# Weight splits, means and softplus steps take other places in an audio tower's loop

## The chip, the cores and the metric

The kernel runs on one core of a Trainium2 chip. The core has five engines with instruction streams of their own: TensorE (PE; its weight loads are shown as PEld), VectorE (DVE), ScalarE (ACT), GpSimd (POOL) and SyncE (SP, which issues the DMAs here). The engines meet only at semaphores. The metric is the device time of one execution in microseconds; lower is better, and a median over several runs is given.

## The reference

The input x has 64 sequences of 256 samples with 128 features, all in fp32. Three stages follow each other; cut to what matters:

```python
patches = x[:, windows_of_16_samples_every_8, :]        # 31 patches per sequence
y = einsum(patches, W) + b; h = layernorm(y) * gamma + beta   # 192 wide

# state-space block on layernorm(h), added to h
xn = layernorm(...) * ln_w + ln_b
z, xBC, dt_raw = split(xn @ W_in)
xBC = silu(causal_conv_4_taps(xBC) + conv_b)
dt = softplus(dt_raw + dt_bias); decay = exp(-dt * exp(A_log))
state = state * decay + dt * x * B; y = state @ C       # over the 31 tokens
g = (y + D * x) * silu(z); g = rmsnorm(g) * rms_w
h = h + (g @ W_out + x_in)

# mixture of 3 experts on layernorm(h): one expert for each sequence,
# chosen by softmax(mean over tokens @ Wg.T)
out = h + score * (gelu(hn @ W1[e] + b1[e]) @ W2[e] + b2[e])
```

## The kernel before, in words

**Two stages.** Stage one runs embedding and state-space block and writes the rows to an internal tensor `hid`; along the way it loads and prepares the expert weights. Stage two chooses the experts, gathers rows and runs the feed-forward layers. The change lies in stage one.

**Bodies.** The 64 sequences are worked on in 8 groups of 8. Each engine has a function `body(g)` that holds its work of one turn, written out by hand in the order in which the engine is to do it. In turn g the engines work on four groups at once: group g is embedded, group g-1 is normalized, projected and convolved, group g-2 is mixed and gated, and group g-3 gets its output rows. Turns 0 to 10 are needed. Each engine writes out the first and the last turns and runs the middle ones (3 or 4 to 6) in a hardware loop. A group is held in two halves (j = 0 and 1) of 4 sequences, 124 tokens each.

**Exact products.** TensorE multiplies in a rounded fp32 form. So each fp32 operand is split into a high part, which ScalarE makes by a copy into that form, and a low part, which is the operand less its high part. The expert weights come in 6 pieces. For piece i SP loads `w1raw` and `w2raw`, ScalarE makes the high parts in turn i+2, and GpSimd makes the low parts with the two subtractions of `split_experts(i)` (L851 of 97x768 elements and L854 of 128x576). SP loads the next piece when both are done.

**What DVE does in a turn.** After the mixing of group g-2 (`mixing_a`, `mixing_b`) come the first half's embedding (`embedding(g, 0, step)`, four steps that depend on each other: L1085, L1087, L1089, and L1092 behind the small L689), the low part of the normalized input (`low_x`, L1158), the gating, and then the convolution of group g-1: `convolve(g-1, i)` for four chunks of 128 channels, three multiply-adds each (L1245). Behind each of them stands one step of the softplus of group g-1: `softplus(q, n)`, n from 0 to 14, each on 12 numbers per partition, each waiting for the one before. Step 12 (L1226) makes `dt`; steps 13 and 14 (L1230, L1233) make `dtA`. The last three softplus steps stand between the steps of the second half's embedding (`embedding(g, 1, step)`). Then `average(g-3)` (L1163) copies the token means of group g-3 out of PSUM, and `norm_a(g, 1)` (L1099) follows.

**The way to the next turn.** GpSimd waits for `dt` and makes `dteye` (L899); then it waits for the statistics of the second embedding (L1092) and makes a root of them (`root_a(g, 1)`, L808 and L809); then it waits for ScalarE's `dec` (L1018, the exponential of `dtA`, which follows the last `silu` of the convolution and a load of the activation table) and makes `deceye` (L907). TensorE's next turn begins with `prepare`: L1466 waits, among others, for the means copied at L1163, and L1473 behind it multiplies with `deceye`. TensorE's turn ends with `emit` (L1521, L1526) and `turn_x` (L1385). DVE's next turn begins with the scaled second half (`statistics_b`), for which GpSimd's `scale` (L817, L818) stands behind `deceye`.

**GpSimd's turn.** `scale` and `root_b` of the second half, a root for the rms norm (L863), half of the mix product (L869), `skip_factors(g-1, 1)` (L843 to L845), the roots for the output rows (L882, L883), the first half's `root_a`, `scale`, `root_b` and `skip_factors(g, 0)`, then `split_experts(g-2)` in turns 2 to 6 (the sixth piece is split in turn 8), then `dteye`, `root_a(g, 1)` and `deceye`.

Of the kernel before, what the change touches and what calls it, by code (L numbers as in the profile page):

```python
# [67 lines left out]
def audio_tower(nc, x, tok_W, tok_b, tok_gamma, tok_beta, ln_w, ln_b, W_in, conv_w, conv_b, dt_bias,  # L68
# [9 lines left out]
    NG = NSEQ // (2 * SB)  # L78
# [17 lines left out]
    CH = NC + 1  # L96
# [8 lines left out]
    with ctx:  # L105
# [252 lines left out]
        PIECES = 2 * NE  # L358
# [332 lines left out]
        def live(g):  # L691

            return not isinstance(g, int) or 0 <= g < NG
# [83 lines left out]
        def _(pool):  # L777
# [79 lines left out]
            def body(g):  # L857
                if live(g - 1):
                    scale(g - 1, 1)
                    root_b(g - 1, 1)  # L860
                if live(g - 3):
                    pool.wait_ge(v_o, OV * (g - 3) + OV_MS)
                    gp.tensor_tensor(rrms[:, :], msq[:, :], neg_half[0:T, :], ALU.pow).then_inc(p_o, 1)  # L863
                if live(g - 2):

                    u = g - 2
                    pool.wait_ge(v_mix, 4 * u + 3)
                    need(pool, t_y, 2 * u)
                    gp.tensor_tensor(  # L869
                        mix[:, 1, :, :].rearrange("p h (n q) -> p h n q", q=SB),  # L870
                        score[:, 1, :].rearrange("p (n q) -> p n q", q=SB).unsqueeze(1)
                        .broadcast_to((T, H, NP, SB)),
                        prod[:, H:2 * H, :].unsqueeze(3).broadcast_to((T, H, NP, SB)),
                        ALU.mult).then_inc(p_mix, 1)
                if live(g - 1):
                    skip_factors(g - 1, 1)
                if live(g - 3):
                    u = g - 3
                    st = Steps(pool, p_o, PO, u)
                    st.n = PO_RR  # L880
                    pool.wait_ge(v_o, OV * u + OV_STAT)
                    st.then(gp.tensor_tensor(var2[:, :], mv2[:, :, 1], eps[0:T, :], ALU.add))  # L882
                    st.did(gp.tensor_tensor(hrow[:, :, DM + 1], var2[:, :], neg_half[0:T, :], ALU.pow))  # L883
                if live(g):
                    root_a(g, 0)
                    scale(g, 0)
                    root_b(g, 0)
                    skip_factors(g, 0)

                if not isinstance(g, int) or 2 <= g < NG - 1:  # L890
                    split_experts(g - 2)
                elif g == NG:
                    split_experts(PIECES - 1)
                if live(g - 1):
                    q = g - 1
                    st = Steps(pool, p_dt, 2, q)
                    pool.wait_ge(v_sp, SP * q + SP_DT)
                    need(pool, v_mix, 4 * (q - 1) + 3)
                    st.did(gp.tensor_tensor(dteye[:, :, :],  # L899
                                            eye[:, :].unsqueeze(1).broadcast_to((T, 2 * H, NP)),  # L900
                                            dt[:, :].unsqueeze(2).broadcast_to((T, 2 * H, NP)), ALU.mult))
                if live(g):
                    root_a(g, 1)
                if live(g - 1):
                    pool.wait_ge(a_dt, 3 * q + 3)
                    need(pool, t_sd, 4 * (q - 1) + 2)
                    st.did(gp.tensor_tensor(deceye[:, :, :],  # L907
                                            eye[:, :].unsqueeze(1).broadcast_to((T, 2 * H, NP)),
                                            dec[:, :].unsqueeze(2).broadcast_to((T, 2 * H, NP)), ALU.mult))
# [129 lines left out]
        def _(dve):  # L1039
# [192 lines left out]
                else:  # L1232
                    st.did(ve.tensor_scalar(dtA[:, :, :], dtA[:, :, :], DECAY_MAX / RATE_UNIT, None, ALU.min))  # L1233

            def convolve(q, i):

                st = Steps(dve, v_cv, 3 * CH, q)
                st.n = 3 * i
                a = acc[:, i, :].rearrange("p (j t) -> p j t", t=T)
                p = taps[:, i, :].rearrange("p (j t) -> p j t", t=T)  # L1240
                dve.wait_ge(a_cv, 2 * CH * q + 2 * (i + 1))
                for back in (1, 2, 3):
                    if back > 1:
                        st.settle()
                    st.did(ve.scalar_tensor_tensor(  # L1245
                        a[:, :, back * SB:T], p[:, :, 0:T - back * SB], cw[:, i, TAPS - 1 - back:TAPS - back],
                        a[:, :, back * SB:T], ALU.mult, ALU.add))
                    softplus(q, 3 * i + back - 1)

            def mean_square(u):  # L1250

# [39 lines left out]
            def body(g):  # L1291
                if live(g - 1):
                    statistics_b(g - 1, 1, 0)
                if live(g - 3):
                    mean_square(g - 3)
                if live(g - 1):
                    statistics_b(g - 1, 1, 1)
                if live(g - 2):
                    mixing_a(g - 2)
                if live(g - 1):  # L1300
                    norm_b(g - 1, 1)
                if live(g - 2):
                    mixing_b(g - 2)
                if live(g):
                    low(2 * g + 1, 1)
                for step in range(4):
                    if live(g - 3):
                        mixed_rows(g - 3, step)
                    if live(g):
                        embedding(g, 0, step)  # L1310
                if live(g - 1):
                    low_x(g - 1)
                if live(g - 2):
                    gating_y(g - 2)
                if live(g - 1):
                    step_sizes(g - 1)
                if live(g - 3):
                    normed_rows(g - 3)
                if live(g + 1):
                    low(2 * g + 2, 0)  # L1320
                if live(g):
                    norm_a(g, 0)
                if live(g - 1):
                    convolve(g - 1, 0)
                if live(g):
                    statistics_b(g, 0, 0)
                if live(g - 2):
                    gating_z(g - 2)
                if live(g):
                    statistics_b(g, 0, 1)  # L1330
                if live(g - 1):
                    convolve(g - 1, 1)
                if live(g):
                    norm_b(g, 0)
                if live(g - 1):
                    convolve(g - 1, 2)
                    convolve(g - 1, 3)
                for step in range(4):
                    if live(g - 1) and 3 * CH + step < SP:
                        softplus(g - 1, 3 * CH + step)  # L1340
                    if live(g):
                        embedding(g, 1, step)
                if live(g - 3):
                    average(g - 3)
                if live(g):
                    norm_a(g, 1)

# [253 lines left out]
```

## Time and profile before

| | |
|---|---|
| median of 3 runs | 417.58 us (417.3 to 418.44) |
| span of the profiled execution, first to last instruction | 415.6 us |
| busy share of the span: PE, DVE, POOL, ACT | 80%, 63%, 46%, 42% |
| mean granted TensorE clock, as a share of 2.4 GHz | 0.849 |

Only the span of the profiled execution is known, not its whole device time; the median lies 1.98 us above the span. Stage one takes roughly the first 302 us of the span, stage two the rest. In the rows below, each instruction is given with its start and duration in microseconds, and in brackets the idle time of its engine just before it with what ended it.

### The profile page before, as it was taken

What the parts mean: (1) busy time and instruction counts of PE and PEld (TensorE: products, weight loads), DVE (VectorE), ACT (ScalarE), POOL (GpSimd) and SP (SyncE); (2) the same over time, 40 slices, a digit from 0 to 9 for tenths busy, and PEclk for the clock granted to TensorE, in tenths of its full rate; (3) what the DMA queues carried; (4) which work ended last, traced back from release to release, by engine and by line L of the source; (5) the groups of instructions that cost most, each with busy time, mean ns of one, the idle gap of its engine ahead of it and who ended that gap; (6) DMA issues with size and microseconds to landing.
All of it is one profiled execution on the core that took longest, in us unless ns stands there. A gap on an engine that the chain in (4) does not pass through costs nothing.

```text
span 415.6 us, 8178 instructions
## 1 busy us (share of the span) xinstructions
PE 334.2 (80%) x2236; PEld 313.9 (76%) x2237; DVE 260.9 (63%) x776; ACT 173.1 (42%) x373; POOL 192.6 (46%) x353
## 2 busy tenths in 40 slices
PE   3829879969979969969979979963308999899991
PEld 3829769959969959959969959953208988888981
DVE  0634678877977977977976877162514655566542
ACT  1611575644653653654553736210004444344430
POOL 2005354554654653663663481131055466666543
PEclk9968998978979979979969955556557999999998
DMA  8633050050050050040020000000011111111100
GB/s 227 150 103 101 3 164 3 6 160 1 25 159 5 24 158 4 21 158 4 20 58 7 20 4 24 0 9 11 18 46 29 30 38 35 34 31 30 26 16 22
DMA packets 16617, 20.62 MB, mean 50 GB/s; under 512 B 7047, under 2 KB 12821, under 8 KB 16397
## 3 DMA queue, kind: packets, MB, share of 16 engines
q1 hardware_dynamic: 12556, 17.15, 13.9%
q0 software_dynamic: 4032, 3.12, 3.2%
q8 instruction: 14, 0.23, 0.2%
q14 instruction: 15, 0.11, 0.1%
HBM read 16.83 MB, written 3.25 MB: 48 GB/s over the span
## 4 chain that ended last, share of the span: by engine, by line
PE 39%; DVE 17%; issue 14%; POOL 12%; DMA 9%; SPq 5%; ACT 2%; POOLq 1%; DVEq 1%; ACTq 0%
PE bank L1403 8%; DMA hid<-hrow 5%; DVE acc L1245 5%; PE bank L613 4%; PE bank L1401 3%; PE bank L1455 3%; PE bank L643 3%; PE bank L1473 3%; PE bank L1494 2%; POOL rows L426 2%; SPq L716 2%; DMA rows<-hid,idg 2%; PE bank L1480 2%; PE bank L1430 2%; POOL rs L833 2%
## 5 line engine op out<-in xcount | busy, mean ns | idle before, releaser
L1403 PE MATMUL bank<-WT,xTh 128*124 128x384 f32 x256 | 87.4, 396 | 0.1
L1401 PE MATMUL bank<-WT,xTl 128*124 128x192 f32 x240 | 65.4, 273 | 0.0
L1245 DVE SCALAR_TENSOR_TENSOR acc<-taps,cw,acc 128x240 f32<-128x240 f32 (+2 forms) x96 | 52.4, 545 | 5.9 <-ACT acc L980 5.9
L1403 PEld LDWEIGHTS bank<-WT,xTh 128*124 128x124 f32 x256 | 53.6, 209 | 0.3 <-issue 0.3
L1401 PEld LDWEIGHTS bank<-WT,xTl 128*124 128x124 f32 x240 | 50.8, 212 | 0.0
L643 PE MATMUL bank<-W2s,hTh 128*124 x108 | 34.2, 365 | 6.9 <-DVE hTl L577 6.7
L1455 PE MATMUL bank<-xnh,WIh 96*128 96x248 f32 x112 | 33.3, 298 | 0.0
L1455 PE MATMUL bank<-xnl,WIh 96*128 96x248 f32 x112 | 33.0, 295 | 0.0
L1455 PE MATMUL bank<-xnh,WIl 96*128 96x248 f32 x112 | 33.0, 295 | 0.0
L426 POOL DMA_INDIRECT rows<-hid,idg x18 | 25.8, 1432 | 12.3 <-issue 12.3
L437 POOL DMA_INDIRECT out<-res,ids x18 | 24.6, 1366 | 13.6 <-issue 13.6
L472 ACT ACTIVATE hTh<-bank 128x372 fp32r<-128x372 f32 x36 | 15.3, 478 | 33.7 <-PE bank L656 33.7
L613 PE MATMUL bank<-W1h,bTh 96*124 x72 | 28.0, 389 | 0.4 <-issue 0.4
L643 PEld LDWEIGHTS bank<-W2s,hTh 128*124 128x124 f32 x108 | 19.9, 185 | 10.4 <-issue 10.2
L1385 PE MATMUL bank<-ident,xraw 128*128 128x128 f32 x128 | 19.0, 295 | 9.1 <-DVE xTl L1065 9.1
L457 ACT ACTIVATE hg<-bank 124x384 f32<-124x384 f32 x36 | 17.7, 490 | 20.0 <-PE bank L613 20.0
L567 DVE TENSOR_SCALAR bb<-rows 124x192 f32<-124x192 f32 x18 | 8.5, 472 | 27.3 <-DMA rows<-hid,idg 27.2
L613 PE MATMUL bank<-W1h,bTl 96*124 x72 | 25.0, 347 | 0.0
L613 PE MATMUL bank<-W1l,bTh 96*124 x72 | 24.9, 346 | 0.0
L636 PE MATMUL bank<-W2s,hTl 128*124 x108 | 24.6, 255 | 0.0
L1385 PEld LDWEIGHTS bank<-ident,xraw 128*128 128x128 f32 x128 | 15.8, 155 | 10.8 <-DMA xraw<-in_x 7.9
L1455 PEld LDWEIGHTS bank<-xnl,WIh 96*128 96x128 f32 x112 | 23.2, 207 | 0.0
(194 smaller groups left out, 888.2 us busy)
## 6 DMA issues: line engine op xcount, KB each, us to landing
xraw<-in_x SPq DMA_DIRECT2D x16, 512.0 KB, 5.3
w1raw<-in_L_ffn_W SPq DMA_DIRECT2D x6, 288.0 KB
w2raw<-in_L_ffn_W SPq DMA_DIRECT2D x6, 288.0 KB, 3.5
wtraw<-in_L_tok_W SPq DMA_DIRECT2D x2, 768.0 KB, 7.0
hid<-hrow SPq DMA_DIRECT2D x16, 94.0 KB
wiraw<-in_L_attn_W_in SPq DMA_DIRECT2D x1, 676.5 KB, 11.4
CT<-BC SPq DMA_DIRECT2D x8, 62.0 KB, 4.0
woraw<-in_L_attn_W_out SPq DMA_DIRECT2D x1, 288.0 KB
```

Source lines behind the costliest of these rows:

```text
L426: gp.indirect_dma_start(out=rows[:, p, :], out_offset=None, in_=hid, in_offset=bass.IndirectOffsetOnAxis(ap=idg[:, p:p + 1], axis=0), boun ...
L437: gp.indirect_dma_start(out=out_rows, out_offset=bass.IndirectOffsetOnAxis(ap=ids[:, p:p + 1], axis=0), in_=res[:, p, :], in_offset=None, ...
L457: ac.activation(hg[:, par, f * FH:(f + 1) * FH], eU[f][0:T, 0:FH], ACT.Gelu)\
L472: ac.activation(hTh[:, p, f * HT:(f + 1) * HT], eH[f][:, 0:HT], ACT.Copy)\
L613: last = te.matmul(eU[f][0:T, 0:FH], a[0:k, par, c * T:(c + 1) * T], b[0:k, w], start=(n == 0), stop=(n == 5))
L636: te.matmul(eD[p][0:T, DM:2 * DM], hTl[:, p, c * T:(c + 1) * T], W2s[:, ds(e_down * FC + c, 1), 0:DM].rearrange("p a d -> p (a d)"), start ...
L643: last = te.matmul(eD[p][0:T, 0:2 * DM], hTh[:, p, c * T:(c + 1) * T], W2s[:, ds(e_down * FC + c, 1), :].rearrange("p a d -> p (a d)"), st ...
L1245: st.did(ve.scalar_tensor_tensor(a[:, :, back * SB:T], p[:, :, 0:T - back * SB], cw[:, i, TAPS - 1 - back:TAPS - back], a[:, :, back * SB: ...
L1385: last = te.transpose(bT[h][:, r * 128:(r + 1) * 128], xraw[:, j, (4 * h + r) * F:(4 * h + r + 1) * F], ident[:, :])
L1401: te.matmul(bE[0:T, DM:2 * DM], lo[:, t % ST, w], WT[:, t, 0:DM], start=False, stop=False, skip_group_check=True)
L1403: last = te.matmul(bE[0:T, 0:2 * DM], hi[:, t % ST, w], WT[:, t, :], start=(t == 0), stop=(t == PL - 1), skip_group_check=True)
L1455: last = te.matmul(bIn[i][:, 0:T2], w[:, c, col:col + 128], a[:, c, :], start=(n == 0), stop=(n == 5))
```

## The change

Three functions are rewritten in order. On GpSimd, `split_experts(g-2)` now stands behind `skip_factors(g-1, 1)`, in turns 2 to 7 (the sixth piece in turn 7). On DVE, `average(g-3)` stands ahead of the second half's embedding, and the 15 softplus steps start ahead of the first convolution chunk and end inside the last one, so that none is left between the embedding's steps.

```diff
@@ GpSimd's body
                 if live(g - 1):
                     skip_factors(g - 1, 1)
+                if piece(g - 2):
+                    split_experts(g - 2)
                 if live(g - 3):
...
                     root_b(g, 0)
                     skip_factors(g, 0)
 
-                if not isinstance(g, int) or 2 <= g < NG - 1:
-                    split_experts(g - 2)
-                elif g == NG:
-                    split_experts(PIECES - 1)
                 if live(g - 1):
@@ VectorE's convolve
-            def convolve(q, i):
+            def convolve(q, i, step):
...
-                    softplus(q, 3 * i + back - 1)
+                    if step + back - 1 < SP:
+                        softplus(q, step + back - 1)
@@ VectorE's body
                 if live(g - 1):
-                    convolve(g - 1, 0)
+                    softplus(g - 1, 0)
+                    convolve(g - 1, 0, 1)
                 if live(g):
                     statistics_b(g, 0, 0)
+                if live(g - 1):
+                    softplus(g - 1, 4)
                 if live(g - 2):
                     gating_z(g - 2)
+                if live(g - 1):
+                    softplus(g - 1, 5)
                 if live(g):
                     statistics_b(g, 0, 1)
                 if live(g - 1):
-                    convolve(g - 1, 1)
+                    softplus(g - 1, 6)
+                    convolve(g - 1, 1, 7)
                 if live(g):
                     norm_b(g, 0)
                 if live(g - 1):
-                    convolve(g - 1, 2)
-                    convolve(g - 1, 3)
+                    softplus(g - 1, 10)
+                    convolve(g - 1, 2, 11)
+                    convolve(g - 1, 3, 14)
+                if live(g - 3):
+                    average(g - 3)
                 for step in range(4):
-                    if live(g - 1) and 3 * CH + step < SP:
-                        softplus(g - 1, 3 * CH + step)
                     if live(g):
                         embedding(g, 1, step)
-                if live(g - 3):
-                    average(g - 3)
                 if live(g):
                     norm_a(g, 1)
```

On GpSimd, in turn 2 (the first with a split), this stood behind the mix product and ahead of `dteye` before; between the two parts lie the first half's root and scale:

```order
L869 TENSOR_TENSOR mix<-score,prod 124x744
L843 TENSOR_TENSOR rs<-rs,ones 124x1
L844 TENSOR_TENSOR rs<-rs,mv 124x1
L845 TENSOR_TENSOR rs<-rs,minus_one 124x1
L808 TENSOR_TENSOR rs<-mv,eps 124x1
...
L845 TENSOR_TENSOR rs<-rs,minus_one 124x1
L851 TENSOR_TENSOR W1l<-w1raw,W1h 97x768
L854 TENSOR_TENSOR W2s<-w2raw,W2s 128x3x192
L899 TENSOR_TENSOR dteye<-eye,dt 124x372
```

The same place of the same engine in the changed kernel:

```order
L869 TENSOR_TENSOR mix<-score,prod 124x744
L843 TENSOR_TENSOR rs<-rs,ones 124x1
L844 TENSOR_TENSOR rs<-rs,mv 124x1
L845 TENSOR_TENSOR rs<-rs,minus_one 124x1
L851 TENSOR_TENSOR W1l<-w1raw,W1h 97x768
L854 TENSOR_TENSOR W2s<-w2raw,W2s 128x3x192
L808 TENSOR_TENSOR rs<-mv,eps 124x1
...
L845 TENSOR_TENSOR rs<-rs,minus_one 124x1
L897 TENSOR_TENSOR dteye<-eye,dt 124x372
```

The two subtractions moved from just ahead of `dteye` to just behind the mix product and its small followers.

On DVE, in turn 3, this stood from the last multiply-add of the convolution to the start of the first norm of the second half before:

```order
L1245 SCALAR_TENSOR_TENSOR acc<-taps,cw,acc 128x2x112
L1222 TENSOR_SCALAR dtw<-dtv 124x12
L1226 SCALAR_TENSOR_TENSOR dt<-dtw 124x12
L1085 TENSOR_TENSOR emb<-bank,tokb 124x192
L1230 TENSOR_TENSOR dtA<-dt,rate 124x12
L1087 TENSOR_TENSOR emb<-bank,emb 124x192
L1233 TENSOR_SCALAR dtA<-dtA 124x12
L1089 BN_STATS st<-emb 124x6
L689 TENSOR_TENSOR idle<-idle 1x1
L1092 BN_AGGR mv<-st 124x2
L1163 COPY means<-bank 96x2x8
L1099 TENSOR_SCALAR h<-emb,mv,rs 124x192
```

In the changed kernel, from the step that makes `dt` on (L1224, L1228 and L1231 are the former L1226, L1230 and L1233; L1243 is the multiply-add, L1161 the copy of the means):

```order
L1224 SCALAR_TENSOR_TENSOR dt<-dtw 124x12
L1243 SCALAR_TENSOR_TENSOR acc<-taps,cw,acc 128x2x112
L1228 TENSOR_TENSOR dtA<-dt,rate 124x12
L1243 SCALAR_TENSOR_TENSOR acc<-taps,cw,acc 128x2x120
L1231 TENSOR_SCALAR dtA<-dtA 124x12
L1243 SCALAR_TENSOR_TENSOR acc<-taps,cw,acc 128x2x116
L1243 SCALAR_TENSOR_TENSOR acc<-taps,cw,acc 128x2x112
L1161 COPY means<-bank 96x2x8
L1083 TENSOR_TENSOR emb<-bank,tokb 124x192
L1085 TENSOR_TENSOR emb<-bank,emb 124x192
L1087 BN_STATS st<-emb 124x6
L689 TENSOR_TENSOR idle<-idle 1x1
```

The step that makes `dt` moved ahead of four multiply-adds, and the copy of the means ahead of the four steps of the embedding.

## Rows read from the trace of the kernel before

**Rows 1.** Timeline of PE, from turn 5's prepare to turn 6's.

```profile
151.04 1.60 PE L1473 MATMUL bank<-deceye,same 124*124 124x372 f32 x2 [1.01 <-POOL deceye L907]
...
176.86 1.07 PE L1385 MATMUL bank<-ident,xraw 128*128 128x128 f32 x8
180.05 0.69 PE L1466 MATMUL bank<-CT,BC 64*124 64x124 f32 x4 [2.12 <-DVE means L1163]
181.75 0.97 PE L1473 MATMUL bank<-deceye,same 124*124 124x372 f32 x1 [1.00 <-POOL deceye L907]
```

**Rows 2.** Timeline of POOL in turn 5, from the split on.

```profile
172.62 1.83 POOL L851 TENSOR_TENSOR W1l<-w1raw,W1h 97x768 f32 x1
174.42 1.56 POOL L854 TENSOR_TENSOR W2s<-w2raw,W2s 128x576 f32 x1
178.17 0.81 POOL L899 TENSOR_TENSOR dteye<-eye,dt 124x372 f32<-124x372 f32 x1 [2.19 <-DVE dt L1226]
180.02 0.19 POOL L808 TENSOR_TENSOR rs<-mv,eps 124x1 f32<-124x1 f32 x1 [1.04 <-DVE mv L1092]
...
180.81 0.80 POOL L907 TENSOR_TENSOR deceye<-eye,dec 124x372 f32<-124x372 f32 x1
```

**Rows 3.** Timeline of ACT in turn 5: the exponential that deceye needs.

```profile
179.56 0.21 ACT L1018 ACTIVATE dec<-dtA 124x12 f32<-124x12 f32 x1
```

**Rows 4.** Timeline of DVE in turn 5, from the first half's norm on.

```profile
171.86 0.38 DVE L1121 TENSOR_SCALAR xc<-h,mv,rs 124x192 f32<-124x192 f32 x1 [0.52 <-POOL rs L833]
...
172.65 2.06 DVE L1245 SCALAR_TENSOR_TENSOR acc<-taps,cw,acc 128x232 f32<-128x232 f32 x1
174.63 1.36 DVE L1218 SCALAR_TENSOR_TENSOR dtw<-dtw 124x12 f32<-124x12 f32 x1
...
178.27 0.73 DVE L1230 TENSOR_TENSOR dtA<-dt,rate 124x12 f32<-124x12 f32 x1
...
179.78 0.16 DVE L1092 BATCH_NORM_AGGREGATE mv<-st 124x2 f32<-124x6 f32 x1
```

**Rows 5.** Timeline of DVE in turn 7, which has no split: the same stretch.

```profile
232.18 0.38 DVE L1121 TENSOR_SCALAR xc<-h,mv,rs 124x192 f32<-124x192 f32 x1 [0.51 <-POOL rs L833]
...
232.97 0.46 DVE L1245 SCALAR_TENSOR_TENSOR acc<-taps,cw,acc 128x232 f32<-128x232 f32 x1
...
237.33 0.16 DVE L1092 BATCH_NORM_AGGREGATE mv<-st 124x2 f32<-124x6 f32 x1
```

**Rows 6.** The line of the split: count; ns min/median/max; first and last start.

```profile
L851 POOL TENSOR_TENSOR W1l<-w1raw,W1h x6: 1804/1828/1831, 80.9 to 247.3; 97x768 f32 x4, 97x768 fp32r<-97x768 f32 x2
```

**Rows 7.** Timeline of POOL and DVE in turn 5, behind the mix product.

```profile
161.91 0.20 POOL L882 TENSOR_TENSOR var<-mv,eps 124x2 f32<-124x2 f32 x1 [3.87 <-DVE hrow L1278]
...
160.16 0.36 DVE L1085 TENSOR_TENSOR emb<-bank,tokb 124x192 f32<-124x192 f32 x1 [2.21 <-PE bank L1403]
...
161.22 0.14 DVE L689 TENSOR_TENSOR idle<-idle 1x1 f32<-1x1 f32 x1
...
162.35 0.67 DVE L1158 TENSOR_TENSOR xnl<-xnf,xnh 96x496 fp32r<-96x496 f32 x1 [0.32 <-ACT xnh L959]
```

**Rows 8.** Timeline of POOL and DVE in turn 8: statistics beside a long POOL instruction.

```profile
243.46 2.03 POOL L869 TENSOR_TENSOR mix<-score,prod 124x744 f32<-124x744 f32 x1
...
244.81 0.62 DVE L1272 BATCH_NORM_STATS2 st<-hrow 124x6 f32<-124x192 f32 x2
```

**Rows 9.** Windows: length, busy (count) by engine, granted clock, DMA share, GB/s.

```profile
150.00:151.00 1.00, 0.03 (x1) 0.00 (x0) 0.75 (x1) 0.46 (x1) 0.90 (x2) 0.68 0.87 315
...
157.00:158.00 1.00, 1.00 (x9) 1.00 (x8) 0.95 (x3) 0.00 (x0) 0.92 (x4) 0.90 0.00 0
...
239.00:240.00 1.00, 0.78 (x2) 0.49 (x3) 0.29 (x1) 0.00 (x0) 0.76 (x2) 0.55 0.00 0
...
254.00:258.00 4.00, 4.00 (x20) 4.00 (x20) 4.00 (x14) 3.29 (x7) 0.00 (x0) 0.50 0.07 19
```

**Rows 10.** Timeline of PE at the start of turn 8.

```profile
239.22 1.60 PE L1473 MATMUL bank<-deceye,same 124*124 124x372 f32 x2 [0.67 <-POOL deceye L907]
```

## The prediction

> **What bounds the kernel now.** The busy shares come first and decide little: TensorE is busy for most of the span, but not in one piece. So I read the timeline of one turn of the loop, TensorE first. In turn 5 it starts on `deceye` at 151.04, in turn 6 at 181.75, so a turn takes 30.71 us [rows 1]. From 151.04 it works almost without a break until `turn_x` ends at 177.93. Then it waits 2.12 us until the means are copied, runs L1466, and waits 1.00 us more for `deceye` [rows 1]. Its own work is 26.89 us and the 0.69 of L1466, 27.58 us in all: 3.13 us of each turn are waiting, and no more than that can come out of a turn unless TensorE's clock changes.
>
> Next, back along that wait. `deceye` starts on GpSimd at 180.81, directly behind the root that waited 1.04 us for VectorE's statistics of the second embedding (L1092, done at 179.94) [rows 2, 4]. The exponential that it also needs was there at 179.77 [rows 3], so VectorE is late, by 1 us more than ScalarE. The means copied after L1092 are late for the same reason. Of the two waits, that for `deceye` ends last: the copy of the means moved ahead would by itself let L1466 run sooner and L1473 no sooner.
>
> Then why VectorE is late. Behind the first half's norm (171.86) a multiply-add takes 2.06 us and a softplus step on 12 numbers 1.36 [rows 4]. Turn 7 has no split and is a control: the same multiply-add takes 0.46 [rows 5]. From the start of L1121 to the end of L1092 turn 5 takes 179.94 - 171.86 = 8.08 us, turn 7 takes 237.49 - 232.18 = 5.31 [rows 4, 5]. The slow instructions lie under GpSimd's two subtractions (172.62 to 175.98), and each ends when one of them ends [rows 2, 4]. VectorE stands still while they run: 2.77 us a turn.
>
> **The change part by part.** *The split leaves this stretch.* That is worth 2.77 us in each turn that has it there. There are six splits; the first starts at 80.9 and the last at 247.3 [rows 6]. The last is that of turn 8, where TensorE works at the low clock (0.50 still at 254 to 258 [rows 9]) and sets the pace; I count nothing for it. Five turns remain, 2 to 6: 13.85 us.
>
> *The split in its new place.* GpSimd waited there for 3.87 us until 161.91, so it is free from 158.04 [rows 7]. The split took 3.36 us (172.62 to 175.98 [rows 2]) and should end at 161.40, half a microsecond ahead of the next thing that GpSimd needs. Behind it are queued the roots of the output rows and the first half's root, and VectorE waits for both only later. VectorE sits idle for the first 2.21 us of that gap [rows 7], waiting for the first embedding. When it goes on, it reads PSUM in L1085, and then takes statistics. Statistics are not held up by a long GpSimd instruction: two ran beside the mix product of turn 8 in 0.62 us [rows 8], the small L689 may be: it would start at 161.22 and wait until 161.40. L1158 behind it waited 0.32 us for ScalarE anyway [rows 7]. So 0.2 us, hidden; if that cover is gone, 0.2 a turn.
>
> By the Trainium skill (SBUF — State Buffer, Who interferes with whom) a VectorE instruction with two inputs in SBUF is blocked for the whole of a GpSimd instruction that started first and reads SBUF. That speaks against the new place, since L689 and L1158 are of that kind, and it is the rival "given back" below. The rows put only L689 under the split.
>
> The next weights can be loaded earlier, since SP waits for the split. ScalarE's copies of them come early in the following turn, and nothing waits for these loads now. In turn 7 the sixth split is new, in the same gap: nothing.
>
> *The softplus steps.* Step 12 now releases `dteye` among the multiply-adds instead of beside the embedding. Its 0.81 us on GpSimd [rows 2] will hold a VectorE instruction there. Before, it held L1230, which took 0.73 [rows 4] where a short instruction takes 0.16, so 0.57. The difference is 0.24 us at most. Two steps (4 and 5) now stand ahead of the statistics that release GpSimd's root for L1121: 0 to 0.3 us, I take half, 0.15. Between L1121 and the embedding there are five steps for six, but two multiply-adds now follow each other directly and the copy of the means stands ahead: about even. The embedding's own steps lose the softplus between them, which stood in their gaps. So the order costs 0.4 us a turn; the bounds are 0 (all of it in gaps) and 1.1 (the whole 0.81 and the whole 0.3).
>
> *The means.* By itself worth nothing, as shown. With `deceye` earlier it is needed: without it L1466 would again wait for L1092.
>
> **The sum.** Turns 2 to 6: 2.77 - 0.4 = 2.37 each, 11.85. Turns 1 and 7 had no split and pay the order, 0.8. In turn 5's own clock: L1092 ends at 177.57 instead of 179.94, `deceye` is done 2.37 earlier, and TensorE, ready at 177.93 + 0.69 = 178.62, starts L1473 at 179.38. It still waits 0.76 us, so the gain is not cut off. What lies behind the loop follows in a chain and moves with it. Span 415.6 - 11.05 = 404.55, and with the 1.98 us by which the median lies above the span, **406.5 us**. By the bounds: 5 x 1.67 - 2 x 1.1 = 6.15 saved, 411.4; 13.85 saved, 403.7.
>
> **The rivals.** *The clock stays up.* The granted clock is 0.68 in 150 to 151 and 0.90 in 157 to 158 [rows 9]: it falls to 1.2 GHz at about 150.36, after TensorE's wait, and is back at 2.4 at about 157.2. Work in 151.04 to 157.2 takes twice as long, 3.1 us lost. If the shorter wait keeps the clock up, the embedding ends up to 3.1 us earlier. Then the split becomes the next wait: VectorE's pairs of SBUF inputs stand under it until 161.40, and L1158 starts at about 161.7 instead of 162.35, 0.6 us gained. 5 x 2.97 - 0.8 = 14.05: 403.5, at the best 5 x 3.37: 400.7. Against it: at the start of turn 8 TensorE waited only 0.67 us [rows 10], and the clock fell all the same (0.55 in 239 to 240 [rows 9]). By the Trainium skill (TensorE: Matmul & The Clock Gate, Part 1) activity releases the throttle and the clock is low by default; by that rule less waiting speaks for this case. I give it 0.18.
>
> *Given back.* The split holds L1158 as long as it held the multiply-adds. For this it would have to begin 0.95 + 2.37 = 3.3 us after 158.04, which needs ScalarE's copies or GpSimd's mix product that much later against VectorE. Nothing shows that. All of it given back: 417.6 to 418.4, chance 0.07; a part of it (411.4 to 416.3): 0.11.
>
> *The low clock lasts longer* (slower). Place: from `prepare` through the small products behind the first embedding. A longer low stretch costs half its length on this path. At 4.74 us more than today's 6.84 it eats the 2.37; a second stretch as long costs 3.42, so 1.05 a turn: 417.6 + 5.25 + 0.8 = 423.6. For it: turn 8 is low still at 254 to 258, far behind the fall. Against: TensorE waits less than before. 0.06.
>
> **How the numbers follow.** The forecast has 0.58. The range 401 to 412 holds it with its bounds, most of the clock case and a little of what is partly given back: 0.8. A change of 0.3% (1.25 us) is about what a measurement of this kernel can tell from none. Faster: 0.58 + 0.18 + 0.11, 0.87; same 0.07; slower 0.06.
>
> **What would show it.** In turn 5 of the changed kernel: no multiply-add above 1.3 us; the stretch from L1121 to the end of L1092's successor (L1090) 5.3 to 6.4 us; the split between the mix product and the roots of the output rows; L1466 without a wait; L1473 still waiting below 1 us for `deceye`; turns of 28.3 us. Wrong would be: L1158's successor waiting for GpSimd by more than half a microsecond, `dteye` holding VectorE for more than 0.8 us, or turns as long as before with the wait at another place.

## The result and the profile after

The changed kernel takes 397.49 us, the median of 4 runs (396.45 to 398.68), beside 417.44 us of the kernel before on the same chip (417.15 to 418.44): a ratio of 0.953, with a 95% interval of 0.9493 to 0.9568. Here and below the ratios leave out runs in a slow state of the chip (two of e10_again and one of e3_before_pe_busy), the medians do not. The forecast of 406.5 us had the sign, but not the size; the time lies 3.5 us below its range. The span of the profiled execution fell from 415.6 to 394.5 us, by 21.1 where 11.05 were forecast.

The page of the changed kernel: span, busy times, and the granted clock in 40 slices.

```profile
span 394.5 us, 8178 instructions
...
PE 320.0 (81%) x2236; PEld 299.1 (76%) x2237; DVE 256.6 (65%) x776; ACT 173.0 (44%) x373; POOL 200.0 (51%) x353
...
PEclk9968998999999999999899755765559999999998
```

The last row is the news. From the 8th to the 19th slice (69 to 187 us) none is below nine tenths of full speed, where the kernel before fell to 1.2 GHz at the start of each turn from 2 to 8 ([rows 9] show turn 5). The changed kernel still falls at the start of turns 2, 7 and 8. The windows of turn 5 and turn 8, start to start of the matmul on `deceye` (L1477 now, L1473 in [rows 1]), put numbers to it; the columns are those of [rows 9]:

```profile
140.66:167.50 26.84, 25.39 (x203) 23.63 (x203) 23.54 (x73) 16.14 (x35) 17.59 (x28) 1.00 0.23 71
...
220.42:247.23 26.81, 23.56 (x123) 22.05 (x123) 16.18 (x55) 12.57 (x27) 8.91 (x15) 0.55 0.04 11
```

Turn 5 takes 26.84 us at full clock; it took 30.71 [rows 1]. The starts of the turns give where the 21.1 us come from: turn 2 is 2.56 us shorter, turns 3 to 6 are shorter by 3.76, 3.83, 3.87 and 3.88, turn 7 by 0.67, turn 8 by 1.77; 0.23 lie ahead of turn 2 and 0.5 behind turn 8.

TensorE in turn 4 of the changed kernel, the counterpart of [rows 1]:

```profile
113.80 0.89 PE L1477 MATMUL bank<-deceye,same 124*124 124x372 f32 x2 [1.00 <-POOL deceye L905]
...
137.98 1.07 PE L1389 MATMUL bank<-ident,xraw 128*128 128x128 f32 x8
138.98 0.69 PE L1470 MATMUL bank<-CT,BC 64*124 64x124 f32 x4
140.66 0.57 PE L1477 MATMUL bank<-deceye,same 124*124 124x372 f32 x1 [0.99 <-POOL deceye L905]
```

L1470 waits for nothing now. The wait for `deceye` is 1.0 us, as long as before, though the wait of 2.12 us ahead of it is gone: at the full clock TensorE has done its turn's work after 25.87 us instead of 27.58, so it arrives early. GpSimd in the same turn, the counterpart of [rows 2, 7]:

```profile
118.22 2.06 POOL L869 TENSOR_TENSOR mix<-score,prod 124x744 f32<-124x744 f32 x1
...
120.79 1.83 POOL L851 TENSOR_TENSOR W1l<-w1raw,W1h 97x768 f32 x1
122.58 1.41 POOL L854 TENSOR_TENSOR W2s<-w2raw,W2s 128x576 f32 x1
124.09 0.68 POOL L884 TENSOR_TENSOR var<-mv,eps 124x2 f32<-124x2 f32 x1
...
138.93 0.19 POOL L808 TENSOR_TENSOR rs<-mv,eps 124x1 f32<-124x1 f32 x1 [2.88 <-DVE mv L1090]
```

The split stands at 120.79 to 123.99. VectorE in that turn, the counterpart of [rows 4, 7]:

```profile
120.66 0.35 DVE L1083 TENSOR_TENSOR emb<-bank,tokb 124x192 f32<-124x192 f32 x1
120.92 0.61 DVE L1271 BATCH_NORM_STATS2 st<-hrow 124x6 f32<-124x192 f32 x2
...
121.71 0.92 DVE L689 TENSOR_TENSOR idle<-idle 1x1 f32<-1x1 f32 x1
...
122.96 1.05 DVE L1277 COPY hrow<-mv 124x2 f32<-124x2 f32 x1
...
124.09 0.63 DVE L1156 TENSOR_TENSOR xnl<-xnf,xnh 96x496 fp32r<-96x496 f32 x1
...
133.56 0.38 DVE L1119 TENSOR_SCALAR xc<-h,mv,rs 124x192 f32<-124x192 f32 x1 [0.52 <-POOL rs L833]
...
135.30 0.78 DVE L1228 TENSOR_TENSOR dtA<-dt,rate 124x12 f32<-124x12 f32 x1
...
138.69 0.16 DVE L1090 BATCH_NORM_AGGREGATE mv<-st 124x2 f32<-124x6 f32 x1
```

Two things are to be seen. The stretch from L1119 to the end of L1090 is 138.85 - 133.56 = 5.29 us, just as in turn 7 before (5.31 [rows 5]) and no longer 8.08. And VectorE has a new stall: the filler L689 takes 0.92 us and a copy of two numbers per partition 1.05, where L689 took 0.14 [rows 7] and the copy, in turn 5 before:

```profile
161.69 0.14 DVE L1278 COPY hrow<-mv 124x2 f32<-124x2 f32 x1
```

Each ends with one of the two subtractions on GpSimd (122.62 and 123.99).

### The profile page after: what moved, and what is told of

It is laid out like the page before. It is cut to its first block, busy times and chain, and to the rows that moved or that the text cites. A ratio compares the mean times of both kernels' runs of the same rounds, so it can differ in the third digit from the quotient of the medians.

```text
span 394.5 us, 8178 instructions
## 1 busy us (share of the span) xinstructions
PE 320.0 (81%) x2236; PEld 299.1 (76%) x2237; DVE 256.6 (65%) x776; ACT 173.0 (44%) x373; POOL 200.0 (51%) x353
## 4 chain that ended last, share of the span: by engine, by line
PE 33%; DVE 20%; issue 14%; POOL 14%; DMA 9%; SPq 5%; ACT 2%; POOLq 1%; DVEq 1%; ACTq 0%
DMA hid<-hrow 6%; PE bank L1407 5%; POOL rows L426 4%; DVE acc L1243 3%; PE bank L1525 3%; PE bank L613 3%; PE bank L1459 3%; PE bank L1389 2%; SPq L716 2%; PE bank L1405 2%; POOL out L437 2%; PE bank L1498 2%; DMA rows<-hid,idg 2%; PE bank L643 2%; PE bank L1477 2%
## 5 line engine op out<-in xcount | busy, mean ns | idle before, releaser
L1407 PE MATMUL bank<-WT,xTh 128*124 128x384 f32 x256 | 79.2, 367 | 0.1
L1405 PE MATMUL bank<-WT,xTl 128*124 128x192 f32 x240 | 61.7, 257 | 0.0
L1407 PEld LDWEIGHTS bank<-WT,xTh 128*124 128x124 f32 x256 | 48.5, 190 | 0.3 <-issue 0.3
L1243 DVE SCALAR_TENSOR_TENSOR acc<-taps,cw,acc 128x240 f32<-128x240 f32 (+2 forms) x96 | 45.2, 471 | 3.8 <-ACT acc L978 3.3
L1405 PEld LDWEIGHTS bank<-WT,xTl 128*124 128x124 f32 x240 | 45.9, 191 | 0.0
L1459 PE MATMUL bank<-xnh,WIh 96*128 96x248 f32 x112 | 34.2, 305 | 0.2 <-ACT acc L978 0.2
L808 POOL TENSOR_TENSOR rs<-mv,eps 124x1 f32<-124x1 f32 x16 | 3.9, 243 | 51.8 <-DVE mv L1090 51.8
L1459 PEld LDWEIGHTS bank<-xnh,WIh 96*128 96x128 f32 x112 | 23.1, 206 | 2.0 <-issue 1.0
```

The lines of the kernel that those rows point to most:

```text
L1243: st.did(ve.scalar_tensor_tensor(a[:, :, back * SB:T], p[:, :, 0:T - back * SB], cw[:, i, TAPS - 1 - back:TAPS - back], a[:, :, back * SB: ...
L1405: te.matmul(bE[0:T, DM:2 * DM], lo[:, t % ST, w], WT[:, t, 0:DM], start=False, stop=False, skip_group_check=True)
L1407: last = te.matmul(bE[0:T, 0:2 * DM], hi[:, t % ST, w], WT[:, t, :], start=(t == 0), stop=(t == PL - 1), skip_group_check=True)
L1459: last = te.matmul(bIn[i][:, 0:T2], w[:, c, col:col + 128], a[:, c, :], start=(n == 0), stop=(n == 5))
```

## The experiments

Times are medians; ratios are against the kernel before on the same chip, with 95% intervals in brackets. "First stretch" is from the start of the matmul on `deceye` to the start of `low_x` (L1158 before, L1156 after), "second stretch" from there to the next matmul on `deceye`; both of turn 5, or of turn 4 where marked *, as the clock fell in turn 5.

| kernel | time, us | ratio | first | second | turn |
|---|---|---|---|---|---|
| before | 417.44 | 1 | 11.31 | 19.40 | 30.71 |
| after | 397.49 | 0.953 [0.9493, 0.9568] | 10.26 | 16.58 | 26.84 |
| e1_split_only | 399.78 | 0.9572 [0.9534, 0.961] | 10.29* | 16.29* | 26.58* |
| e2_order_only | 417.78 | 1.0022 [0.9997, 1.0047] | 10.90 | 19.49 | 30.39 |
| e3_before_pe_busy | 407.23 | 0.9785 [0.9726, 0.9843] | 8.66 | 19.39 | 28.05 |
| e4_after_late_deceye | 414.53 | 0.9922 [0.9879, 0.9966] | 10.57 | 18.55 | 29.12 |
| after_again | 396.34 | 0.9508 [0.9473, 0.9544] | 10.24 | 16.59 | 26.83 |
| e5_split_at_once | 397.30 | 0.9529 [0.9483, 0.9575] | 9.72* | 16.70* | 26.42* |
| e6_no_split | 389.76 | 0.9339 [0.9302, 0.9376] | 8.66 | 16.75 | 25.41 |
| e9_after_tail | 393.68 | 0.9437 [0.9406, 0.9467] | 10.25 | 16.58 | 26.83 |
| e10_after_tail_turns | 393.01 | 0.9444 [0.9396, 0.9492] | 10.25 | 16.58 | 26.83 |
| e11_two_places_tail_turns | 393.69 | 0.9431 [0.9395, 0.9468] | 8.90 | 17.78 | 26.68 |
| e12_at_once_turns | 396.06 | 0.9491 [0.9454, 0.9528] | 9.70 | 16.69 | 26.39 |
| e13_old_order_two_places_tail_turns | 390.80 | 0.9341 [0.9294, 0.9387] | 8.89 | 17.48 | 26.37 |
| e15_old_order_tail_turns | 392.15 | 0.9405 [0.9375, 0.9435] | 10.26 | 16.29 | 26.55 |
| e14_old_order_at_once_tail_turns | 388.71 | 0.9323 [0.9289, 0.9357] | 9.70 | 16.40 | 26.10 |

**The split alone** (e1_split_only): the kernel before, with the split moved and nothing else.

```diff
                     skip_factors(g - 1, 1)
+                if piece(g - 2):
+                    split_experts(g - 2)
...
-                if not isinstance(g, int) or 2 <= g < NG - 1:
-                    split_experts(g - 2)
-                elif g == NG:
-                    split_experts(PIECES - 1)
```

> The kernel before with one edit: GpSimd's split stands behind the mix product; softplus steps and means as before. Theory A (port, then clock): VectorE loses 2.8 us less in each of turns 2 to 6, TensorE's wait at the start of a turn falls from 3.1 to about 1 us, the clock then stays at 2.4 GHz in turns 3 to 6 and gives about 1.0 us a turn more; the order of the small steps is worth nothing. So this edit alone gives nearly all: 396.5 to 400 us, turns of 26.8 to 27.1. Theory B (the new order of softplus and means gives the 1.0 us a turn beyond the 2.8): 401 to 404 us, turns near 27.9. The prediction's own term (the order costs 0.4 a turn): about 394.5 us.

It gives nearly the whole gain. Its turns 3 and 4 are even 0.26 and 0.28 us shorter than those of the changed kernel; but the clock falls again in turns 5 and 6, turn 8 takes 28.57 us, and stage two, which no edit here touches, 1.6 us more (see *The tail*).

**The order alone** (e2_order_only) is the changed kernel with the split where it was.

> The changed kernel with the split put back to its old place: only the softplus steps and the copy of the means have moved. Theory A: 416 to 418.5 us, the multiply-adds still stand 1.3 us and more under the split, and TensorE still waits about 3 us between turn_x and the product with deceye, now mostly behind L1470 instead of ahead of it. Theory B: 411 to 414 us. The prediction's own term: about 420 us.

Nothing is gained. Means are earlier, and most of the wait reappears at `deceye`, as the prediction had it of the means; TensorE at the start of turn 5 of this kernel:

```profile
147.23 0.69 PE L1472 MATMUL bank<-CT,BC 64*124 64x124 f32 x4 [0.83 <-DVE means L1163]
150.31 1.60 PE L1479 MATMUL bank<-deceye,same 124*124 124x372 f32 x2 [2.39 <-POOL deceye L907]
```

**The clock alone** (e3_before_pe_busy): the kernel before, with 15 transposes that nothing reads in the place of TensorE's wait for the means.

```diff
             def prepare(u):
+                pe.wait_ge(a_cv, 2 * CH * (u + 1))
+                for _ in range(15):
+                    te.transpose(bP[1][:, 384:512], ident[:, :], ident[:, :])
```

> The kernel before with 15 transposes of the identity into an unused part of a PSUM bank at the start of prepare, where TensorE waits 2.1 us for the means; nothing else moved. Theory A (the wait lets the clock fall): the clock stays at 2.4 GHz in turns 3 to 6, the first embedding ends some 3 us earlier in the turn, and as the split does not stand there, VectorE gains 1 to 2.4 us a turn: 407 to 413.5 us. Theory B (the clock is no part of it): 416.5 to 419 us, with the same low stretch of 6.8 us in every turn.

The same wait for `deceye` as before, 1.01 us, but at full clock from there on; TensorE at the start of turn 5, and the windows there:

```profile
141.76 0.69 PE L1469 MATMUL bank<-CT,BC 64*124 64x124 f32 x4 [0.63 <-DVE means L1163]
143.46 0.89 PE L1476 MATMUL bank<-deceye,same 124*124 124x372 f32 x2 [1.01 <-POOL deceye L907]
```

```profile
138.00:150.00 12.00, 10.30 (x77) 9.34 (x77) 9.37 (x31) 5.93 (x12) 7.62 (x12) 1.00 0.45 137
150.00:158.00 8.00, 8.00 (x79) 7.84 (x80) 7.90 (x28) 5.52 (x14) 3.56 (x9) 1.00 0.03 6
```

The matmul takes 0.89 us for 1.60 [rows 1], the first stretch 8.66 for 11.31, and the second is unchanged: 2.65 us a turn are the clock's, with the split still in its old place. The clock stays up so in turns 3 to 5; in turn 6 it falls behind the same wait, for about half as long as in the kernel before, and that turn takes 29.33 us.

**A late `deceye`** (e4_after_late_deceye): the changed kernel with three small powers ahead of `deceye` on GpSimd, 2.00 us in all.

```diff
...
+                    for i in range(3):
+                        gp.tensor_tensor(spare[:, 2 * i:2 * i + 2], eps[0:T, :], neg_half[0:T, :], ALU.pow)
                     st.did(gp.tensor_tensor(deceye[:, :, :],
```

> The changed kernel with three small powers on GpSimd (about 2.1 us) ahead of deceye in turns 1 to 8, which bring TensorE's wait back to about 3 us. Theory A: the clock falls at the start of turns 3 to 6 again, and a turn grows by 2.1 us and by about 1.0 us more for the clock: turns near 30.0, 414 to 417 us. Theory B: the clock stays up, turns near 29.0, 410.5 to 413 us.

The clock falls again at the start of every turn from 3 to 7, and the time is A's. The turn is 2.3 us longer, near B's 29.0 and not A's 30.0: the fall in turn 5 is about half as long as in the kernel before and costs the first stretch 0.31 us (10.26 to 10.57). TensorE's row in turn 5, and the window of the granted clock there:

```profile
151.98 1.60 PE L1480 MATMUL bank<-deceye,same 124*124 124x372 f32 x2 [2.49 <-POOL deceye L908]
```

```profile
150.00:158.00 8.00, 6.02 (x31) 5.35 (x32) 4.69 (x12) 2.46 (x5) 6.82 (x10) 0.79 0.22 66
```

**The changed kernel again** (after_again), as the yardstick on the chip of e5, e6 and e9:

> The changed kernel itself, unchanged, so that the three kernels beside it are compared with it on one chip. Theory A (the split's move keeps the clock at 2.4 GHz through turns 3 to 6): the same trace as before, turns 3 to 6 of 26.7 to 26.9 us, 396 to 399 us. Theory B (the clock's staying up was one lucky execution): some of the turns 3 to 6 show a granted clock of 0.50 again, and the time lies over 400 us.

Its trace repeats the first: turns of 26.67 to 26.86, no fall of the clock between 66 and 194.

**The cost of the new place.** e6_no_split cuts both subtractions of the split to 8 columns (the first is shown; the low parts beyond are zero, so that the output lacks what they add), e5_split_at_once starts the split ahead of the skip factors.

```diff
-                gp.tensor_tensor(W1l[:, ds(i * FF, FF)], w1raw[:, :],
+                gp.tensor_tensor(W1l[:, ds(i * FF, 8)], w1raw[:, 0:8],
...
```

> The changed kernel with the split's two subtractions cut to 8 columns each; the low halves of the expert weights beyond these stay zero, so that the output lacks what they add. Theory A (the split's stall of VectorE, some 1.7 us a turn, still sets a part of the turn): turns 2 to 6 of 25.6 to 25.9 us in place of 26.75, five times 0.9 to 1.2 us less, 391 to 393.5 us. Theory B (the split is hidden in the new place, as the prediction took it): within 1 us of the changed kernel beside it.

```diff
+                if piece(g - 2):
+                    split_experts(g - 2)
                 if live(g - 1):
                     skip_factors(g - 1, 1)
-                if piece(g - 2):
-                    split_experts(g - 2)
```

> The changed kernel with the split issued ahead of the skip factors' GpSimd operations, so that it starts some 0.55 us earlier, while VectorE still has less to do. Theory A (in the new place the split holds VectorE from its small copies to the layer norm's multiply, and TensorE waits for that chain at deceye): the turns 2 to 6 become some 0.3 to 0.55 us shorter, 395 to 396 us. Theory B (the split is hidden in its new place, and TensorE's own work sets the turn): no change, within 0.5 us of the changed kernel beside it.

Without the split the time is 6.6 us below that of the changed kernel beside it, even less than A's lowest. VectorE in turn 5 of e6_no_split has neither stall:

```profile
147.78 0.14 DVE L689 TENSOR_TENSOR idle<-idle 1x1 f32<-1x1 f32 x1
...
148.25 0.14 DVE L1279 COPY hrow<-mv 124x2 f32<-124x2 f32 x1
...
148.56 0.67 DVE L1158 TENSOR_TENSOR xnl<-xnf,xnh 96x496 fp32r<-96x496 f32 x1
```

So the new place costs 10.26 - 8.66 = 1.60 us in the first stretch and 1.43 in the turn (26.84 to 25.41). Here too the clock fell once: in turn 4 of e6_no_split, behind a wait of 0.54 us. That short fall costs the first stretch 1.38 us (8.66 to 10.04) where no split stands; beside the split, in turn 5 of e9_after_tail, one as short costs nothing (10.25 for 10.26). The earlier start gave A's turns (26.22 and 26.42 in turns 3 and 4), but not A's time: the clock fell for some 3 us at 141 and at 168, and turn 8 took 28.57 us. The time lies 0.96 us above the changed kernel beside it, outside both forecasts; the intervals overlap. e12_at_once_turns repeats it with six transposes in TensorE's wait:

```diff
+                pe.wait_ge(a_cv, 2 * CH * (u + 1))
+                for _ in range(6):
+                    te.transpose(bP[1][:, 384:512], ident[:, :], ident[:, :])
                 pe.wait_ge(p_dt, 2 * u + 2)
```

> The kernel whose split starts at once (ahead of the skip factors), with six dummy transposes in each turn between the CT and the deceye matmul, and none in the tail. Theory A (starting at once is worth some 0.4 us in each of five turns, and was lost to short falls of the clock and to its later return in turn 8): turns 2 to 6 of 26.2 to 26.45 us, all at full clock, and 394 to 395.5 us if the tail is as in the changed kernel (397 if its clock returns late there, with a turn 8 of 28.57). Theory B (the earlier start is worth nothing): turns of 26.7 us or more.

All of turns 2 to 6 are 26.2 to 26.45 us, as A had it, 3 to 6 at full clock throughout; the time lies between A's two values, as does its turn 8 with 27.11 us. The 0.4 us a turn are real.

**The tail** (e9_after_tail). Turn 8 has little to embed, and TensorE waits there. 7 transposes go ahead of its `deceye`, 12 and 8 ahead of two later waits, 20 into turn 9.

```diff
+                if isinstance(u, int) and u == NG - 2:
+                    warm(NG, 7)
                 pe.wait_ge(p_dt, 2 * u + 2)
...
+                    warm(g, 12)
                     turn_norms(g - 1)
                 if live(g - 2):
+                    warm(g, 8 if live(g - 1) else 20)
                     blend(g - 2)
```

> The changed kernel with 128-column transposes that nothing reads put into TensorE's waits of turns 8 and 9, where the granted clock is 0.50 from 221.6 to 244.6 and again from 252 to 262. Theory A (the clock falls where TensorE waits a turn's start out, so that work in these waits keeps it up; the 1.77 us that the changed kernel gained in turn 8 come from an earlier return of the clock and from nothing else): the clock stays at 1.00 to about 252 or beyond, turn 8 is 25.5 to 26.8 us long, and the time falls by 2 to 5 us against the changed kernel beside it. Theory B (turn 8 is bound by other engines, and its 1.77 us came from the order of the softplus steps): turn 8 stays at 26.8 us within 0.3, and the time within 1 us, or grows by the added work.

Turn 8 takes 21.36 us for 26.73, more than A had hoped, but the time falls by 2.7 only. In the profiled execution, the longest of the seven, the 5.37 us are given back at two places. Turns 2, 4 and 6 became 0.6 to 1.4 us longer in falls of the clock. And stage two, from its first matmul (L589) to the last of TensorE, takes 118.93 us for 116.07 in after_again: the clock comes back later at its start and falls again at its end. Stage two is the same code in every kernel here; it takes 115.9 to 116.8 us in seven of the seventeen profiles and 117.7 to 119.2 in the other ten, e1 and e3 and all kernels with transposes in the tail or the turns among them. So times that differ by 2 us need not differ in the loop, and the turns are the safer comparison.

**Both sets of transposes** (e10_after_tail_turns) add the six of e12_at_once_turns; the text below numbers those three turns one too low.

> The kernel with dummy transposes in the tail, and six more 128-column transposes in every other turn between the CT and the deceye matmul, where TensorE waits some 1.0 us. Theory A (the clock's short falls in turns 1, 3 and 5 of that kernel, which cost it some 0.6 us each, come from this wait): the clock stays at 1.00 from about 66 to 244 us, turns 2 to 6 are 26.6 to 26.9 us, and the time is 391 to 392.5 us. Theory B (the falls have nothing to do with that wait): short falls remain, 393 to 394.5 us.

The clock stays up from 66 to 241 us, but the median, 0.7 us below that of e9_after_tail, doesn't tell the two apart; 393.01 us is B's number, the trace A's. The turns are as long as the changed kernel's although TensorE's wait is down to 0.18 us: the chain through VectorE and GpSimd sets them, not TensorE. In turn 8 the windows of after and of e10_after_tail_turns for the same stretch are:

```profile
230.00:238.00 8.00, 8.00 (x39) 8.00 (x39) 5.19 (x21) 4.19 (x11) 0.00 (x0) 0.50 0.07 20
```

```profile
230.00:238.00 8.00, 5.90 (x48) 5.65 (x48) 7.43 (x27) 6.45 (x15) 1.00 (x1) 1.00 0.11 29
```

Once more on the chip of the last two kernels (e10_again):

> The changed kernel with both sets of dummy transposes once more, as the yardstick on one chip for the two kernels beside it: 392 to 394 us, turns 2 to 6 of 26.6 to 26.9 us.

395.34 us (391.62 to 397.73), ratio 0.9453 [0.9403, 0.9503]. Three runs took 391.6 to 393.3 us and three 397.4 to 397.7; its profile is of the longest, with the clock at 0.50 from 238 to 251, and only its turns 3 to 6 are used here (26.64 to 26.86).

**The split in two places** (e11_two_places_tail_turns): L851 at once, L854 behind the first half's root.

```diff
...
                 if live(g):
                     root_a(g, 0)
+                if piece(g - 2):
+                    split_second(g - 2)
+                if live(g):
                     scale(g, 0)
```

> The kernel with both sets of dummy transposes, and the split in two places: its first subtraction (L851) right behind the mix product, its second (L854) behind the layer norm's first power, where GpSimd waits 1.5 us for VectorE and VectorE reads PSUM. Theory A (what is left of the split's cost, some 1.4 us a turn, is VectorE's small operations held under it, the copy L1277 and the filler L689): the copy falls from 1.05 to about 0.15 us, turns 2 to 6 are 25.6 to 26.2 us, 387 to 390 us. Theory B (the split costs what it takes on GpSimd, wherever it stands): turns of 26.4 us or more, 390.5 us or more.

A's copy fell as expected, but the turn by 0.15 us alone: the stall moved. VectorE in turn 5 of this kernel:

```profile
148.70 0.14 DVE L1283 COPY hrow<-mv 124x2 f32<-124x2 f32 x1
...
150.84 1.82 DVE L1293 TENSOR_SCALAR bn<-hrow 124x192 f32<-124x192 f32 x2
```

and GpSimd:

```profile
151.13 1.41 POOL L857 TENSOR_TENSOR W2s<-w2raw,W2s 128x576 f32 x1
```

L1293 ends just behind the subtraction, 1.2 us late; the same pair in e10_after_tail_turns:

```profile
152.71 0.65 DVE L1287 TENSOR_SCALAR bn<-hrow 124x192 f32<-124x192 f32 x2
```

The first stretch is 1.35 us shorter than there and the second 1.20 longer. A's time didn't come. B's numbers did (but for turn 3, 25.25 us), not its reason: with both subtractions at once the turn is 26.39 us. The cost depends on the place, and this place is no better.

**The order where the clock stays up.** Three kernels have the old order of the small steps and both sets of transposes: with the split in two places, in the changed kernel's place, and at once.

> As the kernel with the split in two places and both sets of dummy transposes, but with VectorE's small steps and the copy of the means in the old order. Theory A (the new order costs some 0.3 us a turn where the clock stays up, as the kernel with the split's move alone showed): turns 2 to 6 shorter by 0.2 to 0.4 us than those of the kernel beside it, 1 to 2 us less in all. Theory B (the order is worth nothing either way): within 0.5 us of it; or the old order is the slower one, since means is copied later and TensorE waits for it ahead of the CT matmul.

> The same with VectorE's small steps and the copy of the means in the order of the kernel before: the new order is the only difference to the kernel beside it, and the clock is held up in both. Theory A (the order costs some 0.3 us a turn, which the prediction put at 0.4): turns 2 to 6 of 26.3 to 26.6 us, and 1 to 3 us less than the kernel beside it. Theory B (the order costs nothing where the split is in its new place, and the shorter turns seen so far came from the other placements of the split): turns within 0.1 us of those beside it, the time within 0.8 us.

> The old order, the split started at once (both subtractions together, ahead of the skip factors), and both sets of dummy transposes. If the earlier start (some 0.4 us a turn) and the old order (some 0.3) add up: turns 2 to 6 of 25.9 to 26.2 us, and 388 to 390.5 us, the fastest kernel of the study. If they hide each other: 390.5 to 392 us.

Each time the second stretch alone is shorter, by 17.78 - 17.48 = 0.30, 16.58 - 16.29 = 0.29 and 16.69 - 16.40 = 0.29 us: the new order costs 0.29 a turn. In the time, e13 stands clear of e11 beside it (2.9 us, but 1.6 of them are turn 2, in which its clock doesn't fall); the intervals of e15 and e10_again overlap. e14 adds the two gains and is the fastest of the study: 388.71 us (385.88 to 390.62), 27 us below the kernel before and some 2% below the changed kernel by their ratios, with the transposes' part in it.

## Why the prediction was wrong, by its own steps

**The step that failed is the forecast's case**: that TensorE's low clock stays as it was. The rival "the clock stays up", given 0.18, was what happened, and it too was mis-sized. Turn 5 term by term, from 30.71 to 26.84 us:

| term | predicted | measured |
|---|---|---|
| the split leaves the stretch | -2.77 | -3.10 (19.39 of e3 to 16.29 of e15) |
| order of the small steps | +0.4 | +0.29 (16.29 to 16.58) |
| the low clock at the turn's start | 0 | -2.65 (11.31 to 8.66 of e3) |
| the split in its new place | 0.2, hidden | +1.60 (8.66 of e6 to 10.26) |
| sum | -2.37 | -3.86 |

*The split leaves*: right, with its mechanism, and 0.33 too small. *The order*: right within its bounds. L1228 under `dteye` takes 0.78 us, as the prediction said that one more instruction would. *The means*: worth nothing by themselves, as said.

*The clock.* The argument against was one row, turn 8, where the clock fell after a wait of 0.67 us [rows 10]. The row was read rightly: TensorE had worked without a break in the 8 us up to 238.

```profile
230.00:238.00 8.00, 8.00 (x66) 7.98 (x65) 6.97 (x31) 6.60 (x13) 3.50 (x9) 1.00 0.08 22
238.00:246.00 8.00, 4.88 (x20) 3.25 (x22) 6.06 (x18) 2.49 (x5) 6.74 (x12) 0.57 0.00 1
```

What failed was to take from it that a short wait drops the clock as surely as a long one. In turns 3 to 6 the falls had come behind 2.12 and 1.00 us of waiting with 0.69 us of work between them [rows 1]. After the change the 1.00 remains and the clock stays. e3 takes the long wait away by work and nothing else, and the clock stays in turns 3 to 5; e4 makes the wait 2.5 us long again, and it falls in every turn. So the link between the long wait and the fall is shown. Behind some 1.0 us it is a matter of the execution: no fall in turns 3 to 6 of two profiles of the changed kernel, two in e1, two in e5 and three in e9, where that wait is no longer than there. That the changed kernel had none was in part luck. The rule of the Trainium skill that the prediction weighed (TensorE: Matmul & The Clock Gate, Part 1) agrees for these turns: less waiting, more clock. Turn 8 of the changed kernel, low through 8.00 us of unbroken work (last section), does not show it.

*The rival's size.* It took 3.1 us for the clock and left 0.6 of them, as the split would hold VectorE to 161.40. The runs give 2.65 less 1.60: 1.05. With the split gone it would have been the whole 2.65 (e6).

*The new place.* Hidden was right only under the low clock, since then VectorE gets the first embedding late. Turn 4 of e4_after_late_deceye, where the clock was low as long as before, has the split in the new place and neither stall:

```profile
132.17 0.15 DVE L690 TENSOR_TENSOR idle<-idle 1x1 f32<-1x1 f32 x1
...
132.65 0.14 DVE L1280 COPY hrow<-mv 124x2 f32<-124x2 f32 x1
```

With the clock up, in turn 4 of the changed kernel, the embedding is there at 120.66, 6.86 us behind the matmul on `deceye` (9.12 in turn 5 before [rows 1, 7]), and two small operations fall under the split. No semaphore lies between them and the split: VectorE and GpSimd meet in more than semaphores here. The prediction saw L689 and did not count the copy L1277. That copy has one input; the prediction drew on the Trainium skill (SBUF — State Buffer, Who interferes with whom) for instructions with two. The same section also lets copies and tensor_scalar take both ports in some modes, so that they and GpSimd block each other, and the traces agree: the copy took 1.05 us for 0.14, and the pair of L1293 in e11 1.82 for 0.65. Statistics went unharmed beside the split, as predicted (L1271 above, 0.61 us).

*Turns 7 and 8.* Turn 7 was to lose 0.4 and gained 0.67; its clock was low for about half as long as before. Turn 8 was given nothing and gained 1.77. Here the windows of after, and the last one of e1_split_only for the same time, point to the cause:

```profile
241.00:244.00 3.00, 3.00 (x12) 3.00 (x13) 0.73 (x3) 2.26 (x5) 0.36 (x1) 0.50 0.00 0
244.00:247.00 3.00, 3.00 (x21) 2.98 (x20) 0.16 (x1) 0.00 (x0) 0.50 (x2) 0.81 0.00 0
```

```profile
244.00:247.00 3.00, 3.00 (x15) 3.00 (x14) 0.00 (x0) 0.00 (x0) 0.00 (x0) 0.50 0.00 0
```

The clock comes back at some 245 us, inside turn 8; in e1_split_only it doesn't, and that turn 8 is 28.57 us long, as before, though it has no split either. Why it came back earlier there, no run tells.

*What the prediction said would be seen*: turns of 28.3 us, and they are 26.84; L1473's successor was to wait below 1 us, and waits 0.99 to 1.00; the multiply-adds under 1.3 us and the 5.3 us from L1119 to L1090 came as said.

## What to carry to other kernels

A wait of TensorE costs more than its length when the clock falls behind it: ask of each change whether the wait ahead of a clock fall shrinks, and price the turn at both clocks, with what then becomes late. Two costs can hide each other: here the split's new place cost nothing while the clock was low for long, and a short fall of the clock between nothing and some 0.6 us a turn once the split stood there (e9_after_tail). A trace that has both shows neither price; take each away in a kernel of its own. And count every small operation under a long GpSimd instruction, copies too: a copy of two numbers can stand for a microsecond.

## What the hardware showed unexpectedly

The granted clock fell without a pattern that these runs explain. With a wait of some 1.0 us in each turn there were no falls between 66 and 192 us in two profiles of the changed kernel, two each in e1 and e5, and three in e9; a wait of 0.54 us was followed by one in e6; with the six transposes in that wait there were none between 66 and 214 in all seven profiles. And it stayed low under unbroken work: in turn 8 of the changed kernel TensorE is busy for 8.00 of 8.00 us from 230 to 238 at a granted clock of 0.50. What decides its return was not settled.
